# TensorE's down product moved behind the next step's output projection, and three places moved in VectorE's order

## The chip, the cores and the metric

The kernel runs on one core of a Trainium2 chip. The metric is the device time of one execution in microseconds (us), given as the median of several runs.

## The reference, cut to what matters

Sixteen sequences of 256 tokens with 128 features pass through an attention block with a layer norm (stage A of the kernel), and then through two local-attention layers with a gated MLP each (stage F), which end in another layer norm. The change acts in stage F.

```python
def _layer(x, wqkv, qs, ksc, wo, lg, lb, w1, b1, w2, b2):
    h = shift_token(x)
    q, k, v = jnp.split(h @ wqkv, 3, axis=-1)
    q = l2norm(q) * qs
    k = l2norm(k) * ksc
    q, k = rotary_xpos(q, k)
    o = local_attention(q, k, v)          # windows of 64, softmax over 128 keys
    x = x + o @ wo                        # "out"
    h = shift_token(x)
    mu, var = h.mean(-1, keepdims=True), h.var(-1, keepdims=True)
    h = (h - mu) / jnp.sqrt(var + 1e-05) * lg + lb
    a, g = jnp.split(h @ w1 + b1, 2, axis=-1)   # "values", "gates", and "mix" (the rest of both)
    h = a * jax.nn.gelu(g, approximate=False)   # uT in the kernel
    x = x + h @ w2 + b2                   # "down", added in "yo"
    return x

x = _layernorm(x + attention(x))          # stage A
y = x
for l in range(2):
    y = _layer(y, ...)                    # stage F
x = _layernorm(x + y)                     # "z", in the second layer's program
```

## The kernel before

Stage F treats one sequence in two steps, one for each tile of 128 tokens (tile 0 and tile 1), so a layer has 32 steps. Every engine runs its own program of a step in a fixed order, and the engines meet at semaphores. A step begins with the scores of its tile on TensorE, which VectorE reads for the row maximum and the subtraction. In between, the projections of the sequence that comes next are prepared (two `qk` and one `v` product in each step, rotated by VectorE and normalised by GpSimd), and the MLP of a sequence from some steps back is done: `F_LATE` gives for each part how many steps after the sequence's first step it comes. `out`, `gates`, `mix`, `values` and `down` share PSUM banks 6 and 7, and `F_FOLLOWING` gives their sequence: the entries take the two banks by turns, and a product waits until the one before it in its bank was read. In the kernel before, `down` is the last product of a tile 1 step on TensorE, and VectorE adds it (`finished`) in the tile 0 step that follows, ahead of the first rotation.

Of the kernel before, what the change touches and what calls it, by code (L numbers as in the profile page):

```python
# [45 lines left out]
F_STEPS = PAIR * TILES  # L46
F_ATT_LAG, F_XO_LAG = 1, 2

F_LATE = {"stats": 4, "norm": 5, "residual": 5, "mT": 6, "gates": 6, "mix": 6, "values": 7, "down": 7, "yo": 8, "z": 9}
F_KEYS = 2 * WINDOW  # L50
F_PAD = WINDOW
F_RING = 4
# [8 lines left out]
def wait(engine, sem, value):  # L61

    if isinstance(value, int) and value <= 0:
        return
    engine.wait_ge(sem, value)
# [81 lines left out]
F_PRE = [("hT", 0), ("qk", 0), ("qk", 1), ("qk", 2), ("qk", 3), ("v", 0), ("v", 1), ("qkT", 0), ("qkT", 1), ("hT", 1)]  # L147
F_PER = {"hT": 1, "qk": 4, "v": 2, "qkT": 4}

F_FOLLOWING = {0: ["out", "gates", "mix"], 1: ["out", "values", "down"]}  # L150
F_PLACES = [0, 1] * 6


# [19 lines left out]
def build(nc, t):  # L173

    ctx = ExitStack()
    with ctx:
# [111 lines left out]
        yo = [sb(f"yo{p}", [P, TILES, DIM]) for p in range(PAIR)]  # L288
# [94 lines left out]
        def f_exists(turn, s, lag=0):  # L383

            if turn in ("first", "second"):
                return F_STEPS * (turn == "second") + s >= lag
            return turn not in ("drain", "drain2") or F_STEPS * (turn == "drain2") + s < lag
# [33 lines left out]
        def prepares(turn, p, ahead=1):  # L421

            return turn not in ("drain", "drain2") and not (turn == "last" and p + ahead >= PAIR)
# [612 lines left out]
        def _(dve):  # L1036
# [129 lines left out]
            def layers_program():  # L1166
# [18 lines left out]
                def guard(index, before, m):  # L1185

                    at = slice(F_HEADS * m, F_HEADS * (m + 1))
                    dve.wait_ge(norm_summed, index + 1)
                    wait(dve, rnorm_set, 4 * before + m + 1)
                    nc.vector.tensor_reduce(norm2[:, at], norm_floor[:, at, :], AX.X, ALU.max).then_inc(guarded, 1)  # L1190
# [68 lines left out]
                def low_part(it, local, turn):  # L1259

                    dve.wait_ge(hT_rounded, PAIR * it + local + 1)
                    nc.vector.tensor_tensor(fhT_low[local % PAIR][:, :], f_bank("hT", local, turn)[:, 0:SEQ],  # L1262
                                            fhT_high[local % PAIR][:, :].bitcast(FP32), ALU.subtract).then_inc(f_read["hT"], 1)
# [37 lines left out]
                def body(it, turn, layer_of):  # L1301
                    for s, p, tile in f_steps(turn):
                        n, unit = F_STEPS * it + s, PAIR * it + p

                        def late(kind):
                            return f_late(turn, s, kind)

                        if f_exists(turn, s):
                            e, m = fE[s % F_RING], fmx[s % 2]
                            both = [banks[k][:, :].rearrange("p (a k) -> p a k", a=4) for k in range(2)]  # L1310
                            dve.wait_ge(f_scored, n + 1)
                            for k in range(2):
                                nc.vector.tensor_reduce(m[:, k, :], both[k], AX.X, ALU.max).then_inc(f_max, 1)  # L1313
                            wait(dve, eT_made, 2 * (n - F_RING) + 2)
                            for k in range(2):
                                dve.wait_ge(f_max, 2 * n + k + 1)
                                ins = nc.vector.tensor_tensor(e[:, k, :, :], both[k], m[:, k, :].unsqueeze(2).broadcast_to([P, 4, F_KEYS]), ALU.subtract)
                            ins.then_inc(f_sub, 1)
                        if tile == 1 and prepares(turn, p, 2):
                            low_part(it, p + 2, turn)  # L1320
                        if late("values") is not None:
                            mixed(it, late("values"), layer_of(late("values")))
                        if late("residual") is not None and layer_of(late("residual")) == LAYERS - 1:
                            both_residuals(it, late("residual"), LAYERS - 1)
                        if late("norm") is not None:
                            normalised(late("norm") % PAIR, PAIR * it + late("norm"))
                        if late("yo") is not None:
                            finished(it, late("yo"), layer_of(late("yo")))
                        if prepares(turn, p):
                            at = 2 * tile  # L1330
                            rotate(4 * (unit + 1) + at, 4 * (p + 1) + at, at, turn, layer_of(p + 1))
                        if f_exists(turn, s, F_XO_LAG):
                            attended(it, s, layer_of)
                        if prepares(turn, p):
                            guard(4 * (unit + 1) + 2 * tile, unit, 2 * tile)
                        if f_exists(turn, s):
                            exponentials_summed(n, s)
                        if late("z") is not None and layer_of(late("z")) == LAYERS - 1:
                            closed(it, late("z"))
                        if late("values") is not None:  # L1340
                            valued(it, late("values"), layer_of(late("values")))
                        if late("stats") is not None:
                            local = late("stats")
                            par = local % PAIR
                            dve.wait_ge(mn_in[par], 80 * (it + local // PAIR + 1))
                            stats(mn[par], mstat[par], mmv[par], m_bn, m_stats, PAIR * it + local)
                        if prepares(turn, p):
                            at = 2 * tile + 1
                            rotate(4 * (unit + 1) + at, 4 * (p + 1) + at, at, turn, layer_of(p + 1))
                            guard(4 * (unit + 1) + at, unit, at)  # L1350
# [6 lines left out]
        def _(pe):  # L1357
# [140 lines left out]
            def layers_program():  # L1498
# [144 lines left out]
                def body(it, turn, layer_of):  # L1643
                    for s, p, tile in f_steps(turn):
                        n, unit = F_STEPS * it + s, PAIR * it + p
                        late, late_s = n - F_ATT_LAG, s - F_ATT_LAG
                        follows = f_exists(turn, s, F_ATT_LAG)

                        def following(kind):
                            local = f_late(turn, s, kind)  # L1650
                            if local is not None:
                                mlp_fill(kind, it, local, turn, layer_of(local))

                        def ahead(kind, local):
                            prepare(it, kind, local, turn, layer_of(local // F_PER[kind]))

                        if f_exists(turn, s):
                            scores(unit, n, p, tile)
                        following("mT")
                        if tile == 1 and prepares(turn, p, 2):  # L1660
                            ahead("hT", p + 2)
                        if prepares(turn, p):
                            ahead("qk", 4 * (p + 1) + 2 * tile)
                        if follows:
                            weights_transposed(late, late_s % F_RING, unit if f_exists(turn, s) else None, tile)
                        if f_exists(turn, s, F_XO_LAG):
                            output(it, s - F_XO_LAG, turn, layer_of((s - F_XO_LAG) // TILES))
                        if prepares(turn, p):
                            ahead("qk", 4 * (p + 1) + 2 * tile + 1)
                        if prepares(turn, p, tile):  # L1670
                            if follows:
                                pe.wait_ge(eT_read, 2 * late + 2)
                            ahead("qkT", 4 * (p + tile) + 2 - 2 * tile)
                        if follows:
                            weighted_values(it, late, late_s // TILES, late_s % TILES)
                        following("values")
                        if prepares(turn, p, tile):
                            pe.wait_ge(f_read["qkT"], 4 * (unit + tile) + 3 - 2 * tile)
                            ahead("qkT", 4 * (p + tile) + 3 - 2 * tile)
                        if prepares(turn, p):  # L1680
                            ahead("v", TILES * (p + 1) + tile)
                        following("gates")
                        following("mix")
                        following("down")

                both_layers(pe, body, pre)

# [55 lines left out]
```

## Time and profile before

| | before |
|---|---|
| median of 3 runs | 1267.22 us (1266.98 to 1267.9) |
| the profiled execution's own time | 1270.72 us |
| its span | 1268.9 us |
| TensorE busy (matmul) | 1173.3 us, 92% |
| VectorE busy | 1123.5 us, 89% |
| GpSimd busy | 1022.9 us, 81% |
| ScalarE busy | 945.6 us, 75% |
| chain that ended last, by engine | PE 52%, DVE 25%, issue 12%, POOL 7% |

The span is that of the one execution that the profiler recorded. PE is TensorE, DVE is VectorE, ACT is ScalarE, POOL is GpSimd. The chain that ended last is followed back from the last instruction: at each step to what released it, or to the instruction before it on its engine. "issue" is time in which the engine waited for nothing that the profile shows. A line number such as L1561 is a line of the kernel before.

### The profile page before, as it was taken

How to read it: one execution, taken by the hardware profiler on the slowest of the kernel's cores; microseconds unless marked ns; L12 is line 12 of the kernel's file. 1: busy time of each engine (PE TensorE's matmuls, PEld its weight loads, DVE VectorE, ACT ScalarE, POOL GpSimd, SP SyncE). 2: the span in 40 equal slices, each digit the busy share in tenths (PEclk: the TensorE clock that was granted, in tenths of full speed). 3: DMA queues.
4: the chain of work that ended last, by engine and by line, in shares of the span. 5: the costliest groups of instructions: out<-in, count | busy, mean ns of one | idle time of the engine just before them, and what ended most of it. 6: DMA issues, size and time to landing. Idle time of an engine off the chain costs nothing.

```text
span 1268.9 us, 36857 instructions
## 1 busy us (share of the span) xinstructions
PE 1173.3 (92%) x12416; PEld 980.3 (77%) x12416; DVE 1123.5 (89%) x2084; ACT 945.6 (75%) x1755; POOL 1022.9 (81%) x1285
## 2 busy tenths in 40 slices
PE   5899999999999999878899999999999898989975
PEld 4688888888888888766678788787877777777764
DVE  3899999999999999949989999999999999999963
ACT  3677777777777777746788888888888787787851
POOL 1688877777777777788999999999998989898941
PEclk8999999999999999989999999999999999999987
DMA  5100000000000000002122121112222221112110
GB/s 140 54 14 14 15 14 12 12 12 12 12 12 12 12 8 10 14 10 52 43 46 52 41 49 43 44 46 50 52 49 50 51 49 47 44 43 54 41 34 24
DMA packets 87053, 44.29 MB, mean 35 GB/s; under 512 B 43908, under 2 KB 80048, under 8 KB 86960
## 3 DMA queue, kind: packets, MB, share of 16 engines
q1 hardware_dynamic: 86960, 43.08, 13.6%
q8 instruction: 55, 0.90, 0.3%
q14 instruction: 38, 0.31, 0.1%
HBM read 19.99 MB, written 6.29 MB: 21 GB/s over the span
## 4 chain that ended last, share of the span: by engine, by line
PE 52%; DVE 25%; issue 12%; POOL 7%; ACT 2%; DVEq 1%; POOLq 0%; ACTq 0%
PE bank L1441 8%; PE bank L1422 8%; PE bank L1406 7%; PE bank L1561 4%; DVE f_sum L1295 4%; PE bank L1600 3%; PE bank L1380 3%; PE bank L1452 3%; PE bank L1540 3%; DVE qT L1180 3%; PE bank L1522 3%; DVE norm_floor L1182 2%; DVE uT L1212 2%; DVE qT L1179 2%; POOL probs L661 2%
## 5 line engine op out<-in xcount | busy, mean ns | idle before, releaser
L661 POOL TENSOR_TENSOR probs<-probs,coef 128x1024 f32<-128x1024 f32 x128 | 240.9, 1903 | 5.0
L722 POOL TENSOR_TENSOR rnorm<-norm,halves 128x8 f32<-128x8 f32 x128 | 211.3, 1651 | 0.0
L713 POOL TENSOR_TENSOR kT<-qT 128x512 f32<-128x512 f32 x128 | 163.5, 1277 | 39.5 <-DVE qT L1180 38.2
L1091 DVE TENSOR_REDUCE mx<-bank 128x16 f32<-128x1024 f32 x128 | 153.3, 1198 | 22.7 <-PE bank L1422 22.2
L1080 DVE TENSOR_REDUCE sums<-probs 128x16 f32<-128x1024 f32 x128 | 154.0, 1217 | 9.1 <-ACT probs L847 7.2
L847 ACT ACTIVATE probs<-probs 128x1024 f32<-128x1024 f32 x128 | 134.9, 1054 | 24.7 <-DVE probs L1097 21.9
L1097 DVE TENSOR_TENSOR probs<-bank,mx 128x1024 f32<-128x1024 f32 x128 | 149.8, 1212 | 0.0
L841 ACT ACTIVATE wT<-bank 128x512 f32<-128x512 f32 x256 | 138.3, 594 | 14.1 <-PE bank L1406 13.6
L725 POOL TENSOR_TENSOR kT<-kT,rnorm 128x512 f32<-128x512 f32 x128 | 133.6, 1044 | 10.0
L1406 PE MATMUL bank<-ident,probs 128*128 128x128 f32 x1024 | 136.9, 277 | 3.5 <-issue 2.9
L1422 PE MATMUL bank<-kT,qT 64*128 64x256 f32 x1024 | 130.2, 394 | 3.3 <-DVE probs L1097 3.0
L1441 PEld LDWEIGHTS bank<-wT,v 128*64 128x64 f32 x2048 | 111.3, 137 | 24.1 <-issue 16.3
L1441 PE MATMUL bank<-wT,v 128*64 128x128 f32 x2048 | 126.9, 277 | 1.8 <-DVE y L1113 1.3
L1406 PEld LDWEIGHTS bank<-ident,probs 128*128 128x128 f32 x1024 | 114.1, 142 | 18.5 <-issue 15.3
L1313 DVE TENSOR_REDUCE fmx<-bank 128x4 f32<-128x512 f32 x128 | 82.5, 686 | 39.0 <-PE bank L1600 38.7
L1422 PEld LDWEIGHTS bank<-kT,qT 64*128 64x128 f32 x1024 | 95.5, 190 | 27.0 <-issue 13.2
L1540 PE MATMUL bank<-hT,w 128*128 128x256 f32 (+1 forms) x384 | 98.4, 393 | 3.8 <-DVE uT L1212 2.3
L855 ACT ACTIVATE oT<-bank 128x256 f32<-128x256 f32 x128 | 47.3, 379 | 73.0 <-PE bank L1441 72.6
L1522 PE MATMUL bank<-wqkv_high,fhT_high 128*128 128x512 f32 x192 | 93.0, 484 | 7.3 <-DVE fhT_low L1262 5.4
L1179 DVE TENSOR_TENSOR qT<-bank,table 128x512 f32<-128x512 f32 x128 | 87.0, 680 | 1.8 <-ACT qT L916 1.5
L763 POOL TENSOR_TENSOR probs<-probs,f_rsum 128x640 f32<-128x640 f32 x64 | 80.4, 1256 | 8.2 <-DVE f_rsum L1299 8.2
L1180 DVE TENSOR_TENSOR qT<-bank,table 128x512 f32<-128x512 f32 x128 | 87.0, 680 | 0.0
(132 smaller groups left out, 3000.4 us busy)
## 6 DMA issues: line engine op xcount, KB each, us to landing
probs<-f_v SPq DMA_DIRECT2D x96, 128.0 KB, 2.3
res<-stage_x SPq DMA_DIRECT2D x48, 128.0 KB, 4.3
xn<-in_x SPq DMA_DIRECT2D x16, 128.0 KB, 2.1
xr<-in_x SPq DMA_DIRECT2D x16, 128.0 KB, 2.1
stage_x<-xo SPq DMA_DIRECT2D x32, 64.0 KB, 1.6
hn<-stage_x SPq DMA_DIRECT2D x32, 64.0 KB
mn<-mid SPq DMA_DIRECT2D x64, 32.0 KB
stage_x<-yo SPq DMA_DIRECT2D x16, 128.0 KB, 2.1
```

The costliest lines, as they stand in the source:

```text
L661: nc.gpsimd.tensor_tensor(out=e[:, :, :, :], in0=e[:, :, :, :], in1=coef[r % 2][:, 2, A_REP * at:A_REP * (at + 1), :].unsqueeze(3).broadca ...
L713: nc.gpsimd.tensor_tensor(out=qk[m][:, :, :], in0=on_self[m % 2][:, :, :], in1=on_partner[m % 2][:, :, :], op=ALU.add).then_inc(added, 1)
L722: nc.gpsimd.tensor_tensor(out=rnorm[:, at], in0=norm2[:, at], in1=halves[:, 0:F_HEADS], op=ALU.pow).then_inc(rnorm_set, 1)
L841: nc.scalar.activation(wT[2 * r + hp][:, :, :, :], banks[4 + hp][:, :], ACT.Copy).then_inc(wT_read, 1)
L847: nc.scalar.activation(e[:, :, :, :], e[:, :, :, :], ACT.Exp).then_inc(exp_done, 1)
L1080: nc.vector.tensor_reduce(sums[r][:, A_REP * at:A_REP * (at + 1), :], E[(s + at) % E_RING][:, :, :, :], AX.X, ALU.add).then_inc(sum_done, 1)
L1091: nc.vector.tensor_reduce(mx[s % 2][:, :, :], score_pair(s), AX.X, ALU.max).then_inc(max_set, 1)
L1097: nc.vector.tensor_tensor(E[s % E_RING][:, :, :, :], score_pair(s), mx[s % 2][:, :, :].unsqueeze(3).broadcast_to([P, A_REP, CHUNKS, CHUNK] ...
L1406: ins = nc.tensor.transpose(banks[4 + hp][:, P * (2 * kb + hh):P * (2 * kb + hh + 1)], e[:, 2 * hp + hh, 2 * kb:2 * kb + 2, :], ident[:, :])
L1422: ins = nc.tensor.matmul(banks[2 * half + a // 2][:, SEQ * (a % 2):SEQ * (a % 2 + 1)], qT[p][lo:lo + A_HD, A_REP * j + a, P * tile:P * (ti ...
L1441: ins = nc.tensor.matmul(bank[A_HD * hh:A_HD * (hh + 1), P * hp:P * (hp + 1)], v[ap][:, kb, A_HD * og:A_HD * (og + 1)], wT[2 * r + hp][:, ...
L1540: return nc.tensor.matmul(bank[0:rows, col:col + SEQ], w1[layer][:, at:at + rows], hT2[par][:, :], start=True, stop=True)
```

## The change

On TensorE `down` moves from the end of the tile 1 step to the tile 0 step that follows, right behind the output projection, and `F_LATE` and `F_FOLLOWING` follow: the sequence in the two banks was out (6), gates (7), mix (6), out (7), values (6), down (7), and becomes out (6), down (7), gates (6), mix (7), out (6), values (7). On VectorE `low_part` moves from behind the subtraction to ahead of it, and `finished` moves from ahead of the first rotation to behind the guard that follows it, ahead of the sum of the exponentials. The instructions themselves are the same.

```diff
-F_LATE = {"stats": 4, "norm": 5, "residual": 5, "mT": 6, "gates": 6, "mix": 6, "values": 7, "down": 7, "yo": 8, "z": 9}
+F_LATE = {"stats": 4, "norm": 5, "residual": 5, "mT": 6, "gates": 6, "mix": 6, "values": 7, "down": 8, "yo": 8, "z": 9}
...
-F_FOLLOWING = {0: ["out", "gates", "mix"], 1: ["out", "values", "down"]}
+F_FOLLOWING = {0: ["out", "down", "gates", "mix"], 1: ["out", "values"]}
 F_PLACES = [0, 1] * 6
...
                             for k in range(2):
                                 nc.vector.tensor_reduce(m[:, k, :], both[k], AX.X, ALU.max).then_inc(f_max, 1)
+                        if tile == 1 and prepares(turn, p, 2):
+                            low_part(it, p + 2, turn)
+                        if f_exists(turn, s):
                             wait(dve, eT_made, 2 * (n - F_RING) + 2)
                             for k in range(2):
                                 dve.wait_ge(f_max, 2 * n + k + 1)
                                 ins = nc.vector.tensor_tensor(e[:, k, :, :], both[k], m[:, k, :].unsqueeze(2).broadcast_to([P, 4, F_KEYS]), ALU.subtract)
                             ins.then_inc(f_sub, 1)
-                        if tile == 1 and prepares(turn, p, 2):
-                            low_part(it, p + 2, turn)
...
                         if late("norm") is not None:
                             normalised(late("norm") % PAIR, PAIR * it + late("norm"))
-                        if late("yo") is not None:
-                            finished(it, late("yo"), layer_of(late("yo")))
                         if prepares(turn, p):
                             at = 2 * tile
                             rotate(4 * (unit + 1) + at, 4 * (p + 1) + at, at, turn, layer_of(p + 1))
...
                         if prepares(turn, p):
                             guard(4 * (unit + 1) + 2 * tile, unit, 2 * tile)
+                        if late("yo") is not None:
+                            finished(it, late("yo"), layer_of(late("yo")))
                         if f_exists(turn, s):
                             exponentials_summed(n, s)
...
                         if f_exists(turn, s, F_XO_LAG):
                             output(it, s - F_XO_LAG, turn, layer_of((s - F_XO_LAG) // TILES))
+                        following("down")
                         if prepares(turn, p):
                             ahead("qk", 4 * (p + 1) + 2 * tile + 1)
...
                         following("gates")
                         following("mix")
-                        following("down")
```

## Rows read from the trace of the kernel before

**Rows 1.** Chain that ended last, first layer, 900 to 945 us: start, length, what.
```profile
906.03 1.58 PE bank L1561 x12
...
907.95 0.87 PE bank L1600 x32
...
918.18 0.75 DVE fmx L1313 x2
```

**Rows 2.** Waits, 700 to 1200 us: waiter, waited for: us in total, times, longest.
```profile
POOL kT L713 <- DVE qT L1180: 29.3, 26, 2.0
DVE fmx L1313 <- PE bank L1600: 25.5, 34, 1.0
PE bank L1561 <- DVE uT L1212: 20.4, 24, 1.6
```

**Rows 3.** The same chain in the second layer, 1060 to 1103 us.
```profile
1098.60 1.60 PE bank L1561 x12
...
1101.50 0.08 DVE fmx L1313
```

## The prediction

> Where the change acts, VectorE and TensorE bound the kernel by turns, joined by one edge. In the first layer the chain of waits runs on VectorE through a tile 1 step up to the gated product, goes to TensorE for down (1.58 us), passes to the next scores (L1600), and stays on TensorE until the maximum at 918.18 [rows 1]. In the second layer VectorE carries nearly the whole chain, but the same edge is in it: from down's start at 1098.60 to the maximum at 1101.50 are 2.9 us [rows 3].
>
> The change cuts that edge. Scores of a tile 0 step no longer stand behind down, which waits for the gated product; over 24 sequences TensorE waited 20.4 us for it, and VectorE 25.5 us for scores, 1.06 us for each sequence [rows 2]. Down's 1.6 us of work moves into the next step, where TensorE's chain is full in the first layer, so there only the bubble of 20.4 / 24 = 0.85 us is surely gained, less what the fuller queue gives back; in the second layer about 1 us, VectorE's wait. The earlier rotation of the tile 0 step feeds GpSimd sooner, whose waits for it are 29.3 / 24 = 1.2 us [rows 2]; that is the bound on the gain, since GpSimd has little other idle time. Moving low_part removes a small wait of the second qk product in tile 1.
>
> I take 0.6 us for each of the first layer's 16 sequences and 0.9 us for each of the second's: 9.6 + 14.4 = 24 us, 1267.2 - 24 = 1243 us. Stage A is untouched.
>
> The strongest way to the other side: down now stands behind the transposes, which wait for GpSimd, and VectorE's addition of it stands ahead of the sum of the exponentials; if VectorE waits there 1.3 us per sequence, the 1.06 us are lost and 0.25 x 32 = 8 us come on top, 1275 us.
>
> I predict 1243 us, 1230 to 1258 us in 8 of 10 cases; faster by over 0.2% with 0.87, within 0.2% with 0.07, slower with 0.06.

## The result and the profile after

The changed kernel is slower.

| | before | after |
|---|---|---|
| median | 1267.1 us | 1282.89 us (1281.28 to 1283.69) |
| ratio to before, 95% interval | | 1.0122 [1.0104, 1.014] |
| span of the profiled execution | 1268.9 us | 1281.9 us |
| one sequence in the first layer | 20.19 us | 21.00 us |
| one sequence in the second layer | 21.84 us | 22.25 us |

The last two lines come from ScalarE's copy of `hT` (L970 in both kernels), which runs once for each sequence. Before, its starts go from 666.99 to 929.43 us over 13 sequences, and from 1014.46 to 1189.17 over 8; after, from 668.36 to 941.31 over 13, and from 1029.29 to 1207.29 over 8. Stage A is as before. The experiments below are read over the same sequences.

In the changed kernel `down` is L1562, the scores' products L1601, the transpose of `hc` for `mT` L1546, a projection L1523, the transposes of the weights L1615 and the output projection L1640; VectorE's lines have the numbers of before, but for the subtraction (L1320).

The chain that ended last, of the kernel after, in the first layer, to be laid beside [rows 1] (start, length, what):

```profile
909.92 1.29 DVE fmx L1313 x2
...
913.22 1.23 DVE hc L1204 x2
...
918.16 0.48 DVE uT L1212
918.64 0.60 DVE qT L1179
919.23 0.61 DVE qT L1180
919.84 0.04 issue
919.89 0.44 PE bank L1546 x2
920.32 0.70 PE bank L1523 x3
921.03 1.07 PE bank L1615 x8
922.10 0.89 PE bank L1640 x8
922.99 1.34 PE bank L1562 x12
...
929.91 0.93 PE bank L1601 x32
930.84 0.02 issue
930.86 1.29 DVE fmx L1313 x2
```

`down` no longer stands between `uT` and the scores. But the chain still crosses from VectorE to TensorE at nearly the same place: the `mT` transpose waits for L1180, the last rotation of the tile 1 step. That rotation reads PSUM bank 2, and `mT` is the next to write that bank. From the end of `uT`'s last product to the next tile 1 maximum are 930.86 - 918.64 = 12.22 us; before they were 918.18 - (905.41 + 0.48) = 12.29 us, by these lines of the same chain in the kernel before:

```profile
905.41 0.48 DVE uT L1212
...
921.30 0.60 DVE hc L1204 x2
...
925.61 0.49 DVE uT L1212
```

So the new edge is shorter, but `down` now lies behind it, and the sum is the same. What grew is VectorE's part ahead of it: from the maximum at 909.92 to the end of `uT` at 918.64 are 8.72 us, where the kernel before took 7.92 us (918.18 to 926.10). Of these 0.80 us, 0.63 are `hc`, which takes 1.23 us in the chain in place of 0.60.

The waits of the kernel after, 700 to 1200 us, to be laid beside [rows 2] (waiter, waited for: us in total, times, longest):

```profile
POOL kT L713 <- DVE qT L1180: 40.2, 28, 2.1
ACT hT L970 <- PE bank L1546: 32.9, 23, 2.1
PE bank L1546 <- DVE qT L1180: 30.4, 23, 2.3
...
DVE fmx L1313 <- PE bank L1601: 21.1, 19, 1.4
...
DVE yo L1243 <- PE bank L1562: 3.5, 5, 0.7
```

TensorE's 20.4 us for `uT` are gone, and 30.4 us for the rotation stand in their place, 1.3 us for each of 23 sequences. VectorE's wait for scores fell only from 25.5 to 21.1 us, and GpSimd's wait for the rotation rose from 29.3 to 40.2 us.

Where VectorE's extra time comes from is seen in the timeline of the kernel before at `hc`, in the first layer (start, length, engine, line, operation, and in brackets the wait ahead of it):

```profile
897.97 1.29 DVE L1313 TENSOR_REDUCE fmx<-bank 128x4 f32<-128x512 f32 x2 [0.32 <-PE bank L1600]
...
900.12 1.64 POOL L722 TENSOR_TENSOR rnorm<-norm,halves 128x8 f32<-128x8 f32 x1
901.10 0.60 DVE L1204 SCALAR_TENSOR_TENSOR hc<-mn,mmv,mrstd 128x128 f32<-128x128 f32 x2
901.84 1.04 POOL L725 TENSOR_TENSOR kT<-kT,rnorm 128x512 f32<-128x512 f32 x1
```

and in the same of the kernel after:

```profile
909.92 1.29 DVE L1313 TENSOR_REDUCE fmx<-bank 128x4 f32<-128x512 f32 x2 [1.36 <-PE bank L1601]
...
911.28 1.64 POOL L722 TENSOR_TENSOR rnorm<-norm,halves 128x8 f32<-128x8 f32 x1
913.00 1.04 POOL L725 TENSOR_TENSOR kT<-kT,rnorm 128x512 f32<-128x512 f32 x1
913.14 1.31 DVE L1204 SCALAR_TENSOR_TENSOR hc<-mn,mmv,mrstd 128x128 f32<-128x128 f32 x2
```

Before, the two `hc` instructions ran beside GpSimd's power (L722) and were done in 0.60 us. Now they start 0.14 us after GpSimd's multiplication of 512 elements (L725), and take 1.31 us: the pair ends 0.41 us after that multiplication, as if the first had stood until its end at 914.04. Counted from the start of VectorE's maximum in the same step (897.97 and 909.92), `hc` starts nearly where it did, after 3.13 us before and 3.22 us now, but GpSimd's power starts after 2.15 us before and 1.36 us now. So VectorE's step begins later against GpSimd's work, after a wait of 1.36 us for the scores in place of 0.32 us. Of 20 `hc` instructions between 700 and 900 us the longest took 1.06 us, where all 18 of before took 0.34 us. All inputs of `hc` lie in SBUF; in the second layer the same holds of `resb` (L1234, both inputs in SBUF), whose median rose from 0.41 to 0.88 us, with a longest of 1.22 us. The Trainium skill, "SBUF — State Buffer", section "Who interferes with whom", states that a VectorE instruction with two SBUF inputs contends with a GpSimd instruction that reads SBUF, and calls the ports that the two engines share an exclusive lock. The multiplication agrees with that. The power does not: it reads SBUF too, and beside it `hc` was not slowed.

The second layer has a further loss. The chain of the kernel after, to be laid beside [rows 3]:

```profile
1095.27 0.44 PE bank L1546 x2
1095.70 1.04 PE bank L1523 x3
1096.74 1.71 PE bank L1615 x8
1098.45 1.37 PE bank L1640 x8
1099.83 1.34 PE bank L1562 x12
```

The projection, the transposes and the output projection take 1.04, 1.71 and 1.37 us, where the first layer's chain had 0.70, 1.07 and 0.89 us for the same instructions. The windows show why (busy time of each engine; behind the engines stands PEclk, the granted clock of TensorE as a share of 2.4 GHz):

```profile
1094.00:1095.00 1.00, 0.00 (x0) 0.00 (x0) 1.00 (x2) 0.00 (x0) 1.00 (x2) 1.00 0.74 211
1095.00:1097.00 2.00, 1.74 (x8) 1.38 (x9) 1.88 (x5) 0.71 (x2) 2.00 (x3) 0.73 0.51 130
1097.00:1098.00 1.00, 1.00 (x6) 1.00 (x5) 1.00 (x3) 0.82 (x2) 1.00 (x1) 0.50 0.06 13
1098.00:1100.00 2.00, 2.00 (x15) 2.00 (x13) 2.00 (x4) 1.74 (x3) 1.82 (x3) 0.67 0.27 74
```

TensorE stood for 2.00 us ahead of `mT`, as its timeline has it (the wait in brackets):

```profile
1095.27 0.44 PE L1546 MATMUL bank<-ident,hc 128*128 128x128 f32 x2 [2.00 <-DVE qT L1180]
```

It then worked at the lower of its two clocks, 1.2 GHz, for a while. Over 960 to 1200 us the mean granted clock is 0.96; before it was 1.00. The Trainium skill, "TensorE: Matmul & The Clock Gate", section "What's actually happening", has the array at 1.2 GHz after it was idle and at 2.4 GHz after it was busy; the trace agrees in the two levels.

### The profile page after: what moved, and what is told of

Its sections match the earlier page's. It is cut to its first block, busy times and chain, and to the rows that moved or that the text cites. A ratio compares the mean times of both kernels' runs of the same rounds, so it can differ in the third digit from the quotient of the medians.

```text
span 1281.9 us, 36858 instructions
## 1 busy us (share of the span) xinstructions
PE 1175.7 (92%) x12416; PEld 982.2 (77%) x12416; DVE 1139.1 (89%) x2084; ACT 954.0 (74%) x1755; POOL 1025.9 (80%) x1285
## 4 chain that ended last, share of the span: by engine, by line
PE 52%; DVE 24%; issue 10%; POOL 9%; ACT 3%; DVEq 1%; POOLq 0%; ACTq 0%
PE bank L1442 8%; PE bank L1423 7%; PE bank L1407 7%; PE bank L1523 4%; DVE qT L1179 3%; DVE qT L1180 3%; PE bank L1381 3%; PE bank L1562 3%; PE bank L1453 3%; PE bank L1615 3%; PE bank L1541 3%; DVE f_sum L1295 3%; DVE uT L1212 2%; PE bank L1629 2%; DVE norm_floor L1182 2%
## 5 line engine op out<-in xcount | busy, mean ns | idle before, releaser
L722 POOL TENSOR_TENSOR rnorm<-norm,halves 128x8 f32<-128x8 f32 x128 | 210.5, 1645 | 0.0
L725 POOL TENSOR_TENSOR kT<-kT,rnorm 128x512 f32<-128x512 f32 x128 | 134.5, 1051 | 10.0
L1442 PEld LDWEIGHTS bank<-wT,v 128*64 128x64 f32 x2048 | 113.0, 139 | 24.3 <-issue 16.6
L916 ACT ACTIVATE qT<-bank 128x512 f32<-128x512 f32 x128 | 76.0, 594 | 43.8 <-PE bank L1523 37.9
L1523 PE MATMUL bank<-wqkv_high,fhT_high 128*128 128x512 f32 x192 | 92.7, 483 | 0.0
L763 POOL TENSOR_TENSOR probs<-probs,f_rsum 128x640 f32<-128x640 f32 x64 | 80.5, 1258 | 10.1 <-DVE f_rsum L1299 10.1
L1179 DVE TENSOR_TENSOR qT<-bank,table 128x512 f32<-128x512 f32 x128 | 86.9, 679 | 1.7 <-ACT qT L916 1.5
```

Source lines behind the costliest of these rows:

```text
L722: nc.gpsimd.tensor_tensor(out=rnorm[:, at], in0=norm2[:, at], in1=halves[:, 0:F_HEADS], op=ALU.pow).then_inc(rnorm_set, 1)
L1442: ins = nc.tensor.matmul(bank[A_HD * hh:A_HD * (hh + 1), P * hp:P * (hp + 1)], v[ap][:, kb, A_HD * og:A_HD * (og + 1)], wT[2 * r + hp][:, ...
L1523: ins = nc.tensor.matmul(bank[:, :], h_part[:, tokens], w_part[layer][:, cols], start=(at == 0), stop=(at == 2))
```

## The experiments

Each kernel is compared with the kernel before on the same chip. Two ask which part of the change costs; two take away one suspected loss each; two combine.

**VectorE's new order alone.** The kernel before, with `low_part` ahead of the subtraction and `finished` behind the guard (the only two parts that move in VectorE's order), and `down` where it was.

> The kernel before with VectorE's new order alone (low_part ahead of the subtraction, yo behind the guard); TensorE's down stays at the end of the tile 1 step. Theory (what costs is that TensorE, with down gone from ahead of the mT transpose, stops there for the last rotation of the step, which still reads mT's bank): without TensorE's part there is no such stop, so 1258 to 1267 us, and TensorE's small wait for low_part (0.3 to 0.5 us a sequence) is gone. Rival (VectorE's new order is what costs, by delaying the subtraction and by putting its normalisation hc beside GpSimd's multiplication): about 1283 us, with hc above 0.34 us here too.

It took 1293.16 us, ratio 1.0202 [1.0173, 1.0231]. The theory's number failed, for it gave VectorE's order no cost. The rival is right that the order costs, but not in how: in the first layer `hc` stayed at a median of 0.34 us and a sequence took 20.31 us, 0.12 us more than before. The loss is in the second layer, 23.97 us for a sequence in place of 21.84. There `resb` took 0.88 us in the median, TensorE waited for `uT` 2.2 us ahead of `down` (22.0 us in 10 times, before 14.3 us in 11), and then its clock fell. TensorE's timeline of this kernel and its windows:

```profile
1090.13 2.93 PE L1562 MATMUL bank<-w,uT 128*128 128x128 f32 x12 [2.17 <-DVE uT L1212]
```

```profile
1090.00:1094.00 4.00, 3.87 (x36) 3.45 (x40) 2.04 (x5) 0.00 (x0) 4.00 (x4) 0.57 0.46 123
```

`down` took 2.93 us at a mean clock of 0.57, where it took 1.60 us in the kernel before [rows 3], and the next scores stand behind it.

**TensorE's move alone.** The changed kernel with VectorE's order put back, so that `finished` stands ahead of the first rotation.

> The changed kernel with VectorE's old order: only TensorE's down is moved, so yo, ahead of the first rotation, waits for it. Theory: the stop ahead of mT stays, and yo's wait of 1 to 1.5 us a sequence is added, 1283 to 1305 us. Rival (VectorE's new order is what costs): about 1267 us or less.

It took 1281.4 us, ratio 1.0118 [1.0094, 1.0142], 2 us under the theory's range and far from the rival's 1267. The stop ahead of `mT` was there in the second layer (11.0 us in 10 times), and `yo` waited for `down` 1.4 us a sequence. The waits of this kernel, 700 to 900 us:

```profile
DVE yo L1243 <- PE bank L1561: 14.1, 10, 1.6
```

`hc` stayed at 0.34 us and `resb` at 0.41 us, and the clock over 960 to 1200 us at 1.00. So each part alone makes the kernel slower, by different waits, and in the first layer neither alone lengthens `hc`.

**`down` ahead of `mT`.** In the changed kernel `down` goes directly behind the scores, so the scores still do not wait for it.

```diff
-F_FOLLOWING = {0: ["out", "down", "gates", "mix"], 1: ["out", "values"]}
+F_FOLLOWING = {0: ["down", "out", "gates", "mix"], 1: ["out", "values"]}
...
                             scores(unit, n, p, tile)
+                        following("down")
                         following("mT")
...
                             output(it, s - F_XO_LAG, turn, layer_of((s - F_XO_LAG) // TILES))
-                        following("down")
```

> The changed kernel with down directly behind the scores of the tile 0 step, ahead of the mT transpose (and first in the banks' sequence); the scores still do not wait for down, and VectorE's order is the new one. Theory: down fills the time in which TensorE stood, its stop ahead of mT falls from 1.0 us (first layer) and 1.7 us (second) to below 0.4 us, its granted clock in the second layer comes back from 0.96 to 1.00, and 32 sequences at 1.0 to 1.3 us less give 1240 to 1255 us. Rival (VectorE's order and its collisions with GpSimd): nothing of that is changed, 1278 to 1285 us.

It took 1258.57 us, ratio 0.9919 [0.9889, 0.9949], 24.3 us under the changed kernel and 3.6 us above the theory's range; four runs took 1258.5 to 1259.7 us and one 1250.8 us. A sequence took 19.71 us in the first layer and 21.70 in the second. The rival's 1278 to 1285 us falls, but its collision did not stay as it was: in the first layer `hc` took 0.34 us each time, though VectorE's order is that of the changed kernel. So the run does not price TensorE's stop alone; of the 1.29 us that a sequence of the first layer gains, about 0.62 are `hc`'s. The waits, 700 to 1200 us, have no line of TensorE ahead of `mT` any more; in its place stands the wait for `uT` ahead of `down`, a third as long:

```profile
PE bank L1562 <- DVE uT L1212: 10.0, 12, 1.3
```

The clock in the second layer is 1.00. `resb` got longer still there, 1.24 us in the median, and even so a sequence took less than the 21.84 us of before.

**`hc` ahead of the subtraction.** In the changed kernel only VectorE's `normalised` moves.

```diff
                             low_part(it, p + 2, turn)
+                        if late("norm") is not None:
+                            normalised(late("norm") % PAIR, PAIR * it + late("norm"))
                         if f_exists(turn, s):
                             wait(dve, eT_made, 2 * (n - F_RING) + 2)
...
-                        if late("norm") is not None:
-                            normalised(late("norm") % PAIR, PAIR * it + late("norm"))
```

> The changed kernel with VectorE's normalisation hc moved from behind uT's first product to ahead of the subtraction, where in the trace GpSimd is in its power, beside which hc took 0.34 us in the kernel before. It prices the longer hc (1.05 us for one of two in the first layer). Theory: hc's 0.65 us lie on the loop of the first layer, so its 15 or so sequences gain 0.6 us each, 1272 to 1276 us, but TensorE's stop ahead of mT and the second layer's lower clock stay. Rival (the collision is the whole loss): 1267 us or less.

It took 1259.96 us, ratio 0.9939 [0.9917, 0.9962]: 22.9 us under the changed kernel, and under the kernel before. That is more than the theory gave it, and on the rival's side of the line. In the first layer a sequence took 20.35 us, 0.65 us less, as the theory had it. The group of `hc`, 700 to 900 us, in the changed kernel:

```profile
L1204 DVE SCALAR_TENSOR_TENSOR hc<-mn,mmv,mrstd 128x128 f32<-128x128 f32 x20 | 12.2, 646 | 0.0
```

and with `hc` moved (busy us, mean ns of one, idle before):

```profile
L1204 DVE SCALAR_TENSOR_TENSOR hc<-mn,mmv,mrstd 128x128 f32<-128x128 f32 x20 | 6.0, 343 | 0.0
```

The 6.2 us less for 10 sequences are the 0.62 us. The theory's miss is the second layer, which it took for untouched: a sequence took 21.20 us in place of 22.25. `resb`, which now starts later beside GpSimd, fell from 0.88 to 0.41 us in the median, TensorE's stop ahead of `mT` shrank from 30.4 to 20.3 us over 700 to 1200 us, and its clock over 960 to 1200 us was 1.00. But the stop is still there, and in the first layer the kernel is still no faster than before (20.19). The waits, 700 to 1200 us:

```profile
PE bank L1546 <- DVE qT L1180: 20.3, 24, 1.6
```

**Both together.** `down` ahead of `mT`, and `hc` ahead of the subtraction.

> The changed kernel with both reliefs together: down directly behind the scores of the tile 0 step, and hc ahead of the subtraction. Theory (two separate losses: TensorE's stop ahead of mT, which down fills, and VectorE's hc and resb, which wait beside GpSimd's multiplication): the gains add, resb falls from a median of 1.24 us to about 0.41 us in the second layer, whose sequences take 20.8 to 21.2 us in place of 21.69, the first layer stays near 19.7, and the kernel takes 1243 to 1253 us. Rival (one loss, which either edit removes): 1257 to 1261 us, as with either alone.

It took 1255.01 us, ratio 0.9898 [0.9882, 0.9915], 2 us above the theory's range and 2 us under the rival's. The two gains of 24.3 and 22.9 us make 27.9 us together, so for the most part they do not add. By layers: the first is near that of `down` moved alone (19.86 us), the second is that of `hc` moved alone (21.20 us). `resb` fell only to 0.72 us, but against `down` moved alone that is 0.52 us less, and a sequence of the second layer took 0.50 us less; in the first layer single `hc` took up to 1.15 us again, as the engines had shifted once more.

**VectorE's new order alone, with `hc` ahead of the subtraction.**

> The kernel before with VectorE's new order alone (which took 1293 us), and with hc moved ahead of the subtraction; down stays at the end of the tile 1 step. Theory (the new order's loss is resb and hc beside GpSimd's multiplication, which makes TensorE stop 2.4 us ahead of down, after which its granted clock falls to about half): resb starts 0.5 us later, past most of that multiplication, the stop is shorter, the granted clock of the second layer comes back from 0.94 to 1.00, its sequences take 21.3 to 22 us in place of 24.06, 1255 to 1268 us in all. Rival (the late yo and low_part ahead of the subtraction cost by themselves): 1285 us or more.

It took 1285.54 us, ratio 1.0147 [1.0116, 1.0177], which is the rival's number. The trace is mixed: `resb` fell only from 0.88 to 0.66 us in the median, and the clock came back only from 0.94 to 0.96. Sequences of the second layer that kept the clock (0.98 to 1.00) took 21.65 to 22.07 us, near the 21.84 of before, and those in which it fell (0.88 to 0.94) took 23.2 to 24.5 us. One of each kind, in the windows of this kernel:

```profile
1062.00:1084.00 22.00, 19.45 (x230) 16.09 (x230) 20.34 (x49) 16.66 (x32) 20.02 (x18) 1.00 0.19 48
1091.00:1115.00 24.00, 21.74 (x230) 17.82 (x229) 20.16 (x49) 16.74 (x31) 21.87 (x20) 0.88 0.18 45
```

So moving `hc` did not cure that order, and the experiment does not settle how much of its loss would be left with `resb` at 0.41 us throughout.

## Why the prediction was wrong

The prediction was 1243 us, 24 us under the kernel before, with a range of 1230 to 1258 us; 1282.9 us were measured, 15.8 us above it.

**The main cause of the slowdown** is that the change shifted VectorE against GpSimd. VectorE's normalisation `hc`, and in the second layer its addition `resb`, both of which read only SBUF, came to lie beside GpSimd's multiplication of 512 elements, and took up to 1.06 us in place of 0.34, and up to 1.22 us in place of 0.41. They stand ahead of the rotation for which TensorE waits, so the whole loop got longer: in the first layer VectorE's part of it grew by 0.80 us a sequence, 0.63 us of that in `hc`. With `hc` alone moved ahead of the subtraction, and nothing else, the changed kernel took 1260.0 us, 22.9 us less and 6 us under the kernel before; in its first layer a sequence took 0.65 us less, of which 0.62 us are `hc`'s own time. In the second layer this goes together with TensorE's clock: at one place it stood for 2.0 us, then ran at 0.50 to 0.73 of full speed, and three of its groups took 4.12 us where they take 2.66 us in the first layer. With `hc` moved, the mean granted clock there was 1.00 again in place of 0.96. How the second layer's gain divides between `resb` and the clock was not measured apart. Nor is this loss apart from TensorE's stop, which is told next: `hc` moved shortened that stop from 30.4 to 20.3 us over 700 to 1200 us, and `down` moved ahead of the stop brought `hc` of the first layer back to 0.34 us without moving it. Their gains of 22.9 and 24.3 us come to 27.9 us together.

**The step that failed first: "the change cuts that edge".** The prediction took the way from `uT` through `down` to the scores for the only tie by which TensorE's next step hangs on VectorE's last one. The scores were indeed freed: the 20.4 us that TensorE waited for `uT` between 700 and 1200 us are gone. But the instruction right behind the scores is the transpose of `hc` for the MLP (`mT`), whose PSUM bank the last rotation of VectorE's step is still reading. Before, TensorE's time in `down` and the scores covered that, and it did not wait there. After, TensorE waited for that rotation 30.4 us over 23 sequences, and everything behind `mT` in its queue waited with it. `down`, 1.34 us long, moved to behind that wait. So the chain from `uT`'s last product to the next maximum was 12.29 us before and 12.22 us after: no gain. Two runs show it. With `down` put directly behind the scores, ahead of `mT`, the wait at `mT` was gone and the kernel took 1258.6 us, 24.3 us less; in the first layer a sequence gained 1.29 us, about twice `hc`'s 0.62. And with `hc` back at 0.34 us, but the wait at `mT` left in, a sequence of the first layer took 20.35 us, no less than the 20.19 of before.

**The gain of 0.6 us a sequence in the first layer, 0.9 us in the second.** These were taken from the wait of 0.85 us ahead of `down` and the 1.06 us that VectorE waited for scores. They measured -0.81 and -0.41 us. The 0.85 us was an average over both layers and was put to the first: there, between 700 and 900 us, TensorE waited 4.3 us in 10 times, 0.43 us a sequence. VectorE's wait for scores fell only from 25.5 to 21.1 us, and in the first layer from 11.3 to 10.7 us.

**"The earlier rotation feeds GpSimd sooner."** It did not: GpSimd's wait for the rotation rose from 29.3 to 40.2 us. What brought GpSimd's multiplication beside `hc` can be read in the first layer: in one sequence laid beside its like VectorE waited 1.36 us for the scores of the tile 1 step, in place of 0.32 us, and GpSimd's power, the instruction ahead of that multiplication, came 0.8 us earlier against VectorE's step. That the stop ahead of `mT` delayed those scores was not tested by itself, but with that stop gone `hc` was back at 0.34 us. The prediction took VectorE's durations as fixed; none of its terms allowed for one that depends on what another engine does at that moment.

**The way to the other side that was named,** VectorE waiting for `down` at its addition (`yo`) for 1.3 us a sequence, was the wrong one: that wait is 3.5 us in all between 700 and 1200 us. It showed where VectorE's order was left as it was: with TensorE's move alone `yo` waited 1.4 us a sequence in the first layer, and the kernel took 1281.4 us.

**What was right:** `down` does fit into the tile 0 step, and the wait of the scores for `uT` was worth removing. With `down` ahead of `mT` and `hc` ahead of the subtraction the kernel took 1255.0 us, 1.0% under the kernel before, half of the forecast gain.

**What stays open:** VectorE's new order alone took 1293.2 us, nearly all of its loss in the second layer, with the lower clock in many sequences; with `hc` moved it still took 1285.5 us. Whether that order costs anything beyond the longer `resb` and the clock is not settled, and its two parts, `low_part` and `finished`, were not moved one at a time.

## What to carry to other kernels

Before an instruction is moved out of the way of another, look at the next two or three instructions in that queue, and at who still reads the buffer that each of them writes: a wait that was covered by the moved work comes to light in its place. Then look at which instructions of VectorE read only SBUF, and what GpSimd does beside them, for here a shift of 0.8 us between the two engines brought one of them from 0.34 to 1.06 us. And a stop of TensorE can cost twice, once as a wait and again as a lower clock behind it.

## What the runs showed of the hardware that was not expected

VectorE's `hc` (two SBUF operands, 128x128) took 0.34 us beside GpSimd's power on 8 elements, though that runs for 1.64 us, and up to 1.06 us beside its multiplication of 512 elements, which runs for 1.04 us. So it is not GpSimd's being busy that slows it, but which instruction it is busy with.

The length of TensorE's stop did not by itself decide the clock: in one kernel a stop of 1.79 us was followed by a `down` of 1.61 us, and another stop of 1.78 us by a `down` of 2.93 us. The granted clock was 1.00 over the first `down` and 0.50 over the second. In TensorE's timeline of the kernel with VectorE's new order and `hc` moved:

```profile
1065.56 1.61 PE L1562 MATMUL bank<-w,uT 128*128 128x128 f32 x12 [1.79 <-DVE uT L1212]
```

```profile
1109.53 2.93 PE L1562 MATMUL bank<-w,uT 128*128 128x128 f32 x12 [1.78 <-DVE uT L1212]
```
